# Order of the last set-up steps in a two-layer graph kernel on eight cores: node list, own mask and third gather

## The chip, the cores and the metric

The kernel runs on all eight cores of one Trainium2 chip. Each core runs the same program on its own share of the nodes and no core waits for another. The metric is the device time of the slowest core, in microseconds (us), where less is better. Cores 0 to 3 are one die and cores 4 to 7 the other.

## The reference

A graph of 4096 nodes with 128 features has a dense adjacency matrix of 0 and 1 (int32) in which few entries are set. Two layers follow one another, each with a residual and a layer norm:

```
a    = (adj == 1)
x1   = layernorm(x + (a @ x / sum(a, 1)) @ W0.T + b0)
Wh   = x1 @ W1 ; f1 = Wh @ a1 ; f2 = Wh @ a2
e    = where(adj > 0, leaky_relu(f1[:, None] + f2[None, :], 0.2), -9e15)
out  = layernorm(x1 + elu(softmax(e, axis=1) @ Wh))
```

A node has only some neighbours, so the 512 nodes of one core need x1 for themselves and for the nodes that they reach. The kernel finds these nodes, makes a list of them, and fetches their rows by gather.

## The kernel before

Each core owns 512 nodes and works in three stages.

**Set-up** (up to about 50 us). SyncE's queue loads x (`xt`) and then the columns of the adjacency matrix that belong to the own nodes, in eight groups of 512 nodes and 1 MB each (`own_t`), in the order 1, 2, ..., 7, 0, through five slots of the buffer `arena`. For every group but the last, VectorE and ScalarE find which nodes are reached (`find_reached`), VectorE turns the group into 0 and 1 in fp8 (`own_binary`), and TensorE adds the group into the sums of the own nodes (`own_group`, 16 matmuls). The last group, number 0, holds the own nodes themselves: ScalarE turns it into 0 and 1 in two steps (`own_binary_end`, lines 510 and 513), TensorE adds it (`own_group(NQ - 1)`), and VectorE makes the mask of the own nodes from it (line 982).

**The node list.** After the first two groups an early list of two chunks of 128 nodes is made, and GpSimd gathers their rows into `early_rec` while the rest of set-up runs. After the seventh group the whole list is made: `flag_nodes` (line 909 on), three small matmuls (`number_slots`), `place_nodes` on VectorE, which makes the operands `at_chunk`, `node_at` and, in four pieces, `at_row` (lines 925 to 950), `list_nodes` on TensorE (28 small matmuls, line 671), and `index_nodes` on VectorE (lines 957 and 959), which signals `index_ready`.

**Rounds.** Each chunk of 128 listed nodes is one round. GpSimd issues its gather in two parts, `rec_first` and `rec_rest` (lines 414 and 416; 128 rows of 4736 words, 2.4 MB in all), VectorE makes 0 and 1 from it (`binary`, lines 1027 to 1033), TensorE transposes that (line 731) and aggregates (line 745), ScalarE copies, and a chain of small steps ends in the scores and in the attention matmuls (line 763). There are twelve rounds here, and five slots for gathered chunks, so the gather of chunk k + 5 is issued in round k. Slots 0 and 1 are `early_rec`. Slots 2 to 4 lie in `arena`, over the slots of the own columns: their first gathers wait until VectorE, ScalarE and TensorE are through with what lies there. On GpSimd these waits are for `own01_ready`, `own01_end_ready` (ScalarE's last group), `xw_made` and `mask_ready` (the own mask).

Every engine runs its own instructions in the order in which the program gives them, and waits where a semaphore isn't yet high enough. The order of the steps around the change is that order, written out by hand. `index_ready` reaches 2 with the whole list; GpSimd, TensorE's first transposes and (by program order) VectorE's first round come after it. Two branches on GpSimd (`pool.If(n_early < k + 1)`) gather chunks 0 and 1 here if the early list did not hold them; in the profiled execution both had been gathered early, so both branches are passed over.

Of the kernel before, what the change touches and what calls it, by code (L numbers as in the profile page):

```python
# [39 lines left out]
NK = NT - OT  # L40
# [7 lines left out]
REC_SLOTS = 5  # L48
# [11 lines left out]
EARLY = 2  # L60
# [34 lines left out]
def build(nc, xt, own_t, x_own, rec_first, rec_rest, w0t, b0, w1_all, out):  # L95
    ctx = ExitStack()
    with ctx:
# [12 lines left out]
        def rec_in(k):  # L110

            s = k % REC_SLOTS
            return early_rec[:, s * REC:(s + 1) * REC] if s < EARLY else arena[:, (s - EARLY) * REC:(s - EARLY + 1) * REC]
# [225 lines left out]
        def there(tiles, count):  # L339

            return [c for c in tiles if c < OT + count]
# [45 lines left out]
        @block.gpsimd  # L387
        def _(pool):
            nc.gpsimd.memset(ident[:], 1.0).then_inc(filled, 1)
            nc.gpsimd.memset(before16[:], 1.0).then_inc(filled, 1)  # L390
            pool.wait_ge(filled, 2)
            nc.gpsimd.affine_select(out=ident[:], in_=ident[:], compare_op=ALU.is_equal, fill=0.0, base=0,
                                    pattern=[[-1, P]], channel_multiplier=1).then_inc(consts, 1)

            nc.gpsimd.affine_select(out=before16[:], in_=before16[:], compare_op=ALU.is_gt, fill=0.0, base=0,
                                    pattern=[[1, P]], channel_multiplier=-1).then_inc(consts, 1)
            nc.gpsimd.iota(iota_i, [[1, P]], base=0, channel_multiplier=0).then_inc(tables, 1)
            nc.gpsimd.iota(node_i[:].rearrange("p (q b) -> p q b", b=NB), [[GROUP, NQ - 1], [1, NB]], base=GROUP - CENTRE,
                           channel_multiplier=NB).then_inc(tables, 1)
            nc.gpsimd.iota(slot_no_i[:], [[P, NK]], base=0, channel_multiplier=1).then_inc(tables, 1)  # L400
            nc.gpsimd.memset(minus_half[:], -0.5).then_inc(norm_consts, 1)
            nc.gpsimd.memset(eps_col[:], EPS).then_inc(norm_consts, 1)

            def gather(k, index=index):

                s = k % REC_SLOTS
                if k >= REC_SLOTS:

                    pool.wait_ge(binned, 2 * (k - REC_SLOTS + 1))
                    pool.wait_ge(mask_ready, OT + k - REC_SLOTS + 1)  # L410
                    pool.wait_ge(xb_ready, k - REC_SLOTS + 1)
                bound = dict(bounds_check=N - 1, oob_is_err=False) if k >= REC_SLOTS else {}
                where = bass.IndirectOffsetOnAxis(ap=index[:, k:k + 1], axis=0)
                pool.indirect_dma_start(rec_in(k)[:, 0:REC_FIRST], None, rec_first[:, :], where, **bound).then_inc(  # L414
                    rec_landed[s], 16)
                pool.indirect_dma_start(rec_in(k)[:, REC_FIRST:REC], None, rec_rest[:, :], where, **bound).then_inc(  # L416
                    rest_landed[s], 16)

            def chain(c):

                pool.wait_ge(vare_ready, c + 1)
                if c >= OT:
                    pool.wait_ge(wh_copied, c - OT + 1)
                nc.gpsimd.tensor_tensor(rstd[:, c % OT:c % OT + 1], vare[:, c % OT:c % OT + 1], minus_half[:, 0:1],  # L424
                                        ALU.pow).then_inc(rstd_ready, 1)


            def first_gathers():
                pool.wait_ge(norm_consts, 2)
                pool.wait_ge(small_landed, 16)  # L430
                pool.wait_ge(b_rows_ready, 1)
                nc.gpsimd.tensor_tensor(xb_own[:], x_own_sb[:], b_rows[:].rearrange("p (t f) -> p t f", t=1).to_broadcast(
                    [P, OT, F]), ALU.add).then_inc(xb_own_ready, 1)
                pool.wait_ge(early_counted, 1)
                pool.wait_ge(index_ready, 1)
                n_early = pool.value_load(early_chunks[0:1, 0:1], min_val=0, max_val=EARLY_GROUPS * NB)
                for k in range(EARLY):
                    with pool.If(n_early > k):
                        pool.wait_ge(own_landed[(NQ - 3) % IN_SLOTS], 16 * ((NQ - 3) // IN_SLOTS + 1))
                        gather(k, early_index)  # L440
                pool.wait_ge(index_ready, 2)
                for k in range(EARLY):
                    with pool.If(n_early < k + 1):
                        gather(k)

                pool.wait_ge(own01_ready, NQ - 1)
                pool.wait_ge(own01_end_ready, 1)
                pool.wait_ge(xw_made, NQ)
                pool.wait_ge(mask_ready, OT)
                for k in range(EARLY, REC_SLOTS):  # L450
                    gather(k)

            def round_of(r, count, n):
                if r < count:
                    pool.wait_ge(rec_landed[r % REC_SLOTS], 16 * (r // REC_SLOTS + 1))
                    if r >= 2:
                        pool.wait_ge(y_ready, OT + r - 1)
                    nc.gpsimd.tensor_tensor(xb[:, r % 2], rec_in(r)[:, OWN:OWN + F].bitcast(F32), b_rows[:],  # L458
                                            ALU.add).then_inc(xb_ready, 1)
                for c in there(sums_of(r), count):  # L460
                    chain(c)
                if r < count and r + REC_SLOTS < LEAST:
                    gather(r + REC_SLOTS)
                elif r < count and r + REC_SLOTS < NK:
                    with pool.If(n > r + REC_SLOTS):
                        gather(r + REC_SLOTS)

            def last_scale(done):

                pool.wait_ge(moments2_ready, done + 1)  # L470
                nc.gpsimd.tensor_tensor(vare2, moments2[:, :, 1], eps_col[:], ALU.add).then_inc(vare2_ready, 1)
                pool.wait_ge(vare2_ready, done + 1)
                nc.gpsimd.tensor_tensor(rstd2, vare2, minus_half[:], ALU.pow).then_inc(rstd2_ready, 1)

            def wide():
                pool.wait_ge(wide_known, 1)
                return pool.value_load(is_wide[0:1, 0:1], min_val=0, max_val=1)

            rounds(pool, mybir.EngineType.Pool, round_of, lambda: last_scale(0), wide, lambda n: last_scale(1), first_gathers)
# [150 lines left out]
        def _(pe):  # L630
# [44 lines left out]
            def own_part():  # L675
                pe.wait_ge(w_landed, 16)
                for q in range(XW_BANKS - 1):
                    project_group(q)
                    if q == 1:
                        pe.wait_ge(w1_landed, 16)  # L680
                        nc.tensor.matmul(wa_ps, w1t_sb, a_sb, start=True, stop=True).then_inc(wa_made, 1)
                        pe.wait_ge(b_landed, 16)
                        pe.wait_ge(ones_ready, 1)
                        nc.tensor.matmul(b_rows_ps, ones[0:1, :], b0_sb[:], start=True, stop=True).then_inc(b_rows_made, 1)
                pe.wait_ge(x_top_ready, 2)
                nc.tensor.matmul(bound_ps, x_top_rows, w0_abs, start=True, stop=True).then_inc(bound_made, 1)
                pe.wait_ge(consts, 2)
                for q in range(XW_BANKS - 1, NQ):
                    project_group(q)
                pe.wait_ge(w1_ready, 1)  # L690
                pe.wait_ge(b_rows_ready, 1)
                for i in range(NQ - 1):
                    if i == EARLY_GROUPS - 1:
                        number_slots(0, EARLY_GROUPS * NB)
                    elif i == EARLY_GROUPS:
                        list_nodes(0, EARLY_GROUPS * NB, EARLY)
                    elif i == NQ - 2:
                        number_slots(1, NK)
                    own_group(i)
                own_group(NQ - 1)  # L700
                list_nodes(1, NK, NK)

            def chain_turn(c):

# [134 lines left out]
        def _(dve):  # L839
# [123 lines left out]
            def own_part():  # L963
# [4 lines left out]
                for i in range(NQ - 1):  # L968
# [8 lines left out]
                    if i == EARLY_GROUPS:  # L977
                        index_nodes(0, EARLY)

                flag_nodes(1, NK)  # L980
                dve.wait_ge(own_landed[(NQ - 1) % IN_SLOTS], 16 * ((NQ - 1) // IN_SLOTS + 1))
                nc.vector.tensor_scalar(mask[:, 0:OT, :].rearrange("p t i -> p (t i)"),
                                        own_in[:, (NQ - 1) % IN_SLOTS].rearrange("p b i -> p (b i)"), 0.0, None,
                                        ALU.is_gt, saturate=False).then_inc(mask_ready, OT)
                place_nodes(1, NK, NK)
                index_nodes(1, NK)
                dve.wait_ge(at_step, 4)

# [265 lines left out]
```

## Time and profile before

| | |
|---|---|
| three runs | 153.2, 153.89, 159.63 us; median 153.89 us |
| profiled execution, its own time | 154.19 us |
| its span on the slowest core (core 3) | 152.4 us |
| shares of the span, core 3 | PE 77%, VectorE 78%, ScalarE 46%, GpSimd 41% busy |
| moved by DMA, core 3 | 38.8 MB, mean 254 GB/s over the span |

Between the span and the profiled execution's time lie 1.8 us in which nothing is recorded. An engine's busy time leaves out register, branch and DMA-issuing work, so "idle" in a row can be time spent on those. In rows of the timeline the columns are start, time, engine, line, operation, output and inputs, count, and in brackets the idle time ahead of it and what ended it. In rows of the windows they are the stretch and its length, the busy time (and instructions) of PE, its weight loads, VectorE, ScalarE and GpSimd, then TensorE's granted clock as a share of full speed, the share of the DMA engines that were busy, and the GB/s that they moved.

### The profile page before, as it was taken

How to read it: one execution, taken by the hardware profiler on the slowest of the kernel's cores; microseconds unless marked ns; L12 is line 12 of the kernel's file. 1: busy time of each engine (PE TensorE's matmuls, PEld its weight loads, DVE VectorE, ACT ScalarE, POOL GpSimd, SP SyncE). 2: the span in 40 equal slices, each digit the busy share in tenths (PEclk: the TensorE clock that was granted, in tenths of full speed). 3: DMA queues.
4: the chain of work that ended last, by engine and by line, in shares of the span. 5: the costliest groups of instructions: out<-in, count | busy, mean ns of one | idle time of the engine just before them, and what ended most of it. 6: DMA issues, size and time to landing. Idle time of an engine off the chain costs nothing.

```text
span 152.4 us, 2747 instructions; the slowest of 8 cores (146.6 to 152.4 us)
## 1 busy us (share of the span) xinstructions
PE 116.7 (77%) x905; PEld 101.1 (66%) x905; DVE 118.2 (78%) x302; ACT 69.8 (46%) x190; POOL 62.8 (41%) x68
## 2 busy tenths in 40 slices
PE   0092699888839299979299599999999899995700
PEld 0092599667628177868288487989988889984600
DVE  5149599899792799999673879969797989817792
ACT  3000499776660021565335555664264343645411
POOL 4000300018500678899886097985504033411011
PEclk9998558999986758999869789999999999999975
DMA  2999999999999859999999999999999950000001
GB/s 80 244 276 325 361 327 329 337 329 320 292 299 316 331 160 294 275 296 331 310 340 337 341 322 354 318 343 309 359 349 340 329 224 6 0 0 0 0 2 69
DMA packets 5928, 38.78 MB, mean 254 GB/s; under 512 B 845, under 2 KB 1358, under 8 KB 1998
## 3 DMA queue, kind: packets, MB, share of 16 engines
q0 software_dynamic: 3456, 27.32, 54.5%
q1 hardware_dynamic: 2160, 10.95, 22.4%
q10 hardware_dynamic: 290, 0.26, 0.5%
q8 instruction: 9, 0.15, 0.4%
q14 instruction: 13, 0.11, 0.3%
HBM read 40.04 MB, written 0.26 MB: 264 GB/s over the span
## 4 chain that ended last, share of the span: by engine, by line
DMA 31%; PE 21%; POOL 17%; issue 13%; DVE 9%; ACT 6%; SPq 1%; POOLq 1%; DVEq 0%; ACTq 0%
DMA arena<-rec_rest,index 17%; DMA arena<-xt 7%; POOL arena L414 6%; DMA arena<-own_t 6%; PE ps L745 6%; PE ps L638 4%; PE ps L652 3%; POOL xb L458 3%; PE ps L763 3%; POOL arena L416 3%; POOL early_rec L416 2%; PE ps L731 2%; ACT a L510 1%; ACT own L513 1%; PE ps L671 1%
## 5 line engine op out<-in xcount | busy, mean ns | idle before, releaser
L745 PE MATMUL ps<-xparts,a01t 128*128 128x257 f16 x384 | 52.4, 289 | 2.5 <-ACT a01t L553 2.3
L745 PEld LDWEIGHTS ps<-xparts,a01t 128*128 128x128 fp8e5 x384 | 39.4, 103 | 10.1 <-issue 3.2
L424 POOL TENSOR_TENSOR rstd<-vare,minus_half 128x1 f32<-128x1 f32 x16 | 19.6, 1226 | 32.1 <-DVE vare L1015 32.1
L553 ACT ACTIVATE a01t<-ps 128x512 f32<-128x512 f32 x24 | 13.8, 598 | 23.5 <-PE ps L731 23.3
L731 PE MATMUL ps<-ident,a 128*128 128x128 f32 x96 | 15.1, 292 | 6.7 <-DVE a L1033 4.3
L652 PE MATMUL ps<-xparts,own 128*128 128x257 f16 x128 | 16.9, 290 | 4.4 <-ACT own L513 2.7
L638 PE MATMUL ps<-w0t_sb,arena 128*128 128x128 f32 x64 | 12.8, 383 | 8.6 <-DMA arena<-xt 7.4
L638 PEld LDWEIGHTS ps<-w0t_sb,arena 128*128 128x128 f32 x64 | 12.2, 293 | 9.0 <-issue 8.9
L652 PEld LDWEIGHTS ps<-xparts,own 128*128 128x128 fp8e5 x128 | 12.7, 103 | 7.6 <-ACT own L513 3.0
L731 PEld LDWEIGHTS ps<-ident,a 128*128 128x128 f32 x96 | 11.5, 149 | 8.3 <-DVE a L1033 5.8
L414 POOL DMA_INDIRECT arena<-rec_first,index x6 | 11.1, 1848 | 11.5 <-issue 11.5
L503 ACT ACTIVATE a<-arena 128x512 int8<-128x512 int32 x21 | 13.0, 628 | 3.5 <-DMA arena<-own_t 3.5
L1033 DVE TENSOR_SCALAR a<-arena 128x2048 fp8e5<-128x2048 int32 x6 | 8.3, 1389 | 5.5 <-DMA arena<-rec_rest,index 5.5
L562 ACT ACTIVATE weights<-e_rows,e2s 128x512 f32<-128x512 f32 (+1 forms) x16 | 12.3, 802 | 0.2
L763 PE MATMUL ps<-whs,weights 128*128 128x129 f32 x96 | 12.1, 276 | 0.2 <-DVE weights L1080 0.2
L1068 DVE SCALAR_TENSOR_TENSOR weights<-weights,e2s,mask 128x512 f32<-128x512 f32 (+1 forms) x12 | 8.6, 740 | 4.1 <-ACT weights L562 4.0
L763 PEld LDWEIGHTS ps<-whs,weights 128*128 128x128 f32 x96 | 11.3, 192 | 0.4 <-DVE weights L1080 0.4
L534 ACT ACTIVATE x1t<-ps 128x128 f32<-128x128 f32 x16 | 4.4, 278 | 15.2 <-PE ps L712 14.5
L538 ACT ACTIVATE e2s<-ps,rstd 128x2 f32<-128x2 f32 x16 | 4.2, 263 | 13.7 <-PE ps L718 12.0
L414 POOL DMA_INDIRECT early_rec<-rec_first,early_index x2 | 3.3, 1630 | 17.0 <-DMA arena<-own_t 16.7
L862 DVE TENSOR_REDUCE x_top<-arena 128x1 f32<-128x1024 f32 x4 | 4.8, 1217 | 5.6 <-issue 5.4
L895 DVE TENSOR_SCALAR own<-arena 128x2048 int8<-128x2048 int32 x7 | 8.8, 1253 | 0.0
(138 smaller groups left out, 210.0 us busy)
## 6 DMA issues: line engine op xcount, KB each, us to landing
arena<-own_t SPq DMA_DIRECT2D x8, 1024.0 KB, 17.1
arena<-xt SPq DMA_DIRECT2D x4, 512.0 KB, 8.9
x_own_sb<-x_own SPq DMA_DIRECT2D x1, 256.0 KB, 10.5
w_all_sb<-w_all ACTq DMA_DIRECT2D x1, 129.0 KB, 4.2
out<-arena SPq DMA_DIRECT2D x1, 128.0 KB, 1.8
out<-arena ACTq DMA_DIRECT2D x1, 128.0 KB, 2.0
arena<-rec_first,index POOLq DMA_INDIRECT x6
arena<-rec_rest,index POOLq DMA_INDIRECT x6, 23.6
```

Source lines behind the costliest of these rows:

```text
L414: pool.indirect_dma_start(rec_in(k)[:, 0:REC_FIRST], None, rec_first[:, :], where, **bound).then_inc(rec_landed[s], 16)
L424: nc.gpsimd.tensor_tensor(rstd[:, c % OT:c % OT + 1], vare[:, c % OT:c % OT + 1], minus_half[:, 0:1], ALU.pow).then_inc(rstd_ready, 1)
L503: nc.scalar.activation(junk[:, b], own_in[:, i % IN_SLOTS, b], ACT.Relu, accum_out=reach[:, (q - 1) * NB + b:(q - 1) * NB + b + 1]).then_i ...
L553: nc.scalar.activation(a01t[:, k % 2, half * N // 8:(half + 1) * N // 8].bitcast(F32), ps[:, 2 + half, :], ACT.Copy).then_inc(copied, 1)
L562: nc.scalar.activation(weight[:, c % 2, cols], e1_rows[:, cols], ACT.Relu, bias=e2a_minus[:, c:c + 1], scale=e2[:, c:c + 1]).then_inc(weig ...
L638: mm = nc.tensor.matmul(ps[:, XW_BANK + q % XW_BANKS, b * F:(b + 1) * F], xt_sb[:, (q * NB + b) * P:(q * NB + b + 1) * P], w0t_sb[:], star ...
L652: mm = nc.tensor.matmul(ps[:, OWN_BANKS[c], 0:XW], own01[:, q * NB + b, c * P:(c + 1) * P].bitcast(F8), xparts[:, q * NB + b, :], start=(i ...
L731: mm = nc.tensor.transpose(ps[:, 2 + half, j * P:(j + 1) * P], words[:, j * P:(j + 1) * P], ident[:])
L745: mm = nc.tensor.matmul(ps[:, 4 + k % 2, 0:XW], a01t_tiles[:, k % 2, q, :, b], xparts[:, q * NB + b, :], start=(q == 0 and b == 0), stop=( ...
L763: mm = nc.tensor.matmul(att_ps(t), prob_of(c)[:, t * P:(t + 1) * P], whs[:, c, :], start=(c == first and t % ATT == 0), stop=(c == last), ...
L895: nc.vector.tensor_scalar(own01[:, q * NB:(q + 1) * NB, :].rearrange("p b i -> p (b i)"), own_in[:, i % IN_SLOTS].rearrange("p b i -> p (b ...
L1068: nc.vector.scalar_tensor_tensor(prob_of(c)[:, cols], weight[:, c % 2, cols], e2a[:, c:c + 1], mask[:, c, cols], ALU.add, ALU.mult).then_i ...
```

## The change

Three steps change places, and nothing is added or taken away. TensorE makes the whole node list ahead of the matmuls of the last group of own columns, not behind them. VectorE makes the own mask behind the operands of the list, not ahead of them. GpSimd waits for the own columns and the mask first, then issues the third gather (chunk 2), and only then comes to the two branches of the first two chunks; the gathers of chunks 3 and 4 follow.

```diff
@@ GpSimd, first_gathers
                 pool.wait_ge(index_ready, 2)
-                for k in range(EARLY):
-                    with pool.If(n_early < k + 1):
-                        gather(k)
-
                 pool.wait_ge(own01_ready, NQ - 1)
                 pool.wait_ge(own01_end_ready, 1)
                 pool.wait_ge(xw_made, NQ)
                 pool.wait_ge(mask_ready, OT)
-                for k in range(EARLY, REC_SLOTS):
+                gather(EARLY)
+                for k in range(EARLY):
+                    with pool.If(n_early < k + 1):
+                        gather(k)
+                for k in range(EARLY + 1, REC_SLOTS):
                     gather(k)
@@ TensorE, own_part
-                own_group(NQ - 1)
                 list_nodes(1, NK, NK)
+                own_group(NQ - 1)
@@ VectorE, own_part
                 flag_nodes(1, NK)
+                place_nodes(1, NK, NK)
                 dve.wait_ge(own_landed[(NQ - 1) % IN_SLOTS], 16 * ((NQ - 1) // IN_SLOTS + 1))
                 nc.vector.tensor_scalar(mask[:, 0:OT, :].rearrange("p t i -> p (t i)"),
                                         own_in[:, (NQ - 1) % IN_SLOTS].rearrange("p b i -> p (b i)"), 0.0, None,
                                         ALU.is_gt, saturate=False).then_inc(mask_ready, OT)
-                place_nodes(1, NK, NK)
                 index_nodes(1, NK)
```

## Rows read from the trace of the kernel before

**Rows 1.** Span and mean granted TensorE clock of each core.
```profile
core 0: 149.1 us, clock 0.912
core 1: 151.4 us, clock 0.891
core 2: 148.9 us, clock 0.902
core 3: 152.4 us, clock 0.893
core 4: 152.2 us, clock 0.925
core 5: 146.6 us, clock 0.920
core 6: 147.6 us, clock 0.924
core 7: 150.1 us, clock 0.902
```
**Rows 2.** The page's slices of the span (3.8 us each), core 3.
```profile
GB/s 80 244 276 325 361 327 329 337 329 320 292 299 316 331 160 294 275 296 331 310 340 337 341 322 354 318 343 309 359 349 340 329 224 6 0 0 0 0 2 69
```
**Rows 3.** The chain that ended last on core 3: start us, us, what.
```profile
91.50 26.48 DMA arena<-rec_rest,index
...
118.01 1.24 DVE a L1033
```
**Rows 4.** Timeline of core 3 from the end of flagging to the third gather.
```profile
39.38 0.19 DVE L915 TENSOR_TENSOR flag_before<-flag_cum,flag 128x28 f16<-128x28 f16 x1
...
40.38 1.23 DVE L982 TENSOR_SCALAR mask<-arena 128x2048 fp8e5<-128x2048 int32 x1 [0.81 <-DMA arena<-own_t]
41.53 0.18 DVE L925 TENSOR_TENSOR slot<-ps,far 128x28 int32<-128x28 f32 x1
...
43.51 3.31 DVE L949 TENSOR_TENSOR weights<-a01t,slot_parts 128x896 f16<-128x896 f16 x4
...
44.40 3.41 PE L652 MATMUL ps<-xparts,own 128*128 128x257 f16 x16 [2.72 <-ACT own L513]
...
47.60 1.94 PE L671 MATMUL ps<-weights 128*128 128x28 f16 x28
49.58 0.18 DVE L957 SCALAR_TENSOR_TENSOR index<-ps,beyond 128x23 uint32<-128x23 f32 x1 [2.75 <-PE ps L671]
...
50.58 1.23 DVE L1027 TENSOR_SCALAR a<-early_rec 128x2048 fp8e5<-128x2048 int32 x1 [0.75 <-issue]
51.06 2.40 POOL L414 DMA_INDIRECT arena<-rec_first,index  x1 [10.75 <-issue]
```
**Rows 5.** The same wait of VectorE for the list, cores 4 and 0.
```profile
50.37 0.18 DVE L957 SCALAR_TENSOR_TENSOR index<-ps,beyond 128x23 uint32<-128x23 f32 x1 [2.96 <-PE ps L671]
...
46.66 0.18 DVE L957 SCALAR_TENSOR_TENSOR index<-ps,beyond 128x23 uint32<-128x23 f32 x1 [0.89 <-PE ps L671]
```
**Rows 6.** Windows of core 3: around the hole, and the rounds after it.
```profile
core 3: us, PE busy (x) PEld busy (x) DVE busy (x) ACT busy (x) POOL busy (x), PEclk, DMA share, GB/s
...
52.00:58.00 6.00, 5.58 (x26) 4.03 (x27) 5.72 (x19) 1.19 (x2) 4.92 (x5) 0.50 0.65 210
58.00:117.00 59.00, 52.85 (x430) 46.19 (x429) 49.17 (x120) 29.14 (x88) 41.17 (x38) 0.94 0.99 326
```
**Rows 7.** Windows around the hole, cores 4, 5, 1 and 0 in this order.
```profile
51.00:57.00 6.00, 3.94 (x17) 2.92 (x18) 5.42 (x16) 1.19 (x2) 4.32 (x3) 0.50 0.29 93
...
51.00:57.00 6.00, 6.00 (x39) 4.76 (x38) 5.72 (x19) 0.60 (x1) 5.15 (x4) 0.68 0.95 362
...
50.00:55.00 5.00, 3.93 (x17) 2.93 (x18) 4.79 (x16) 1.20 (x2) 4.19 (x4) 0.51 0.38 120
...
50.00:57.00 7.00, 6.59 (x42) 5.25 (x42) 6.72 (x22) 1.19 (x2) 5.78 (x5) 0.67 1.01 401
```
**Rows 8.** Core 7 in round 3: TensorE's wait, and its clock after it.
```profile
72.05 0.66 PE L731 MATMUL ps<-ident,a 128*128 128x128 f32 x4 [2.15 <-DVE a L1033]
...
74.00:76.00 2.00, 2.00 (x12) 1.61 (x11) 1.93 (x6) 0.60 (x1) 1.29 (x1) 0.50 0.98 322
```

More of the change, by code:

```diff
@@ L699, in own_part @@
                     own_group(i)
+                list_nodes(1, NK, NK)
                 own_group(NQ - 1)
-                list_nodes(1, NK, NK)
             def chain_turn(c):
```

## The prediction

> **What bounds the kernel now.** I read the cores first. The time is the slowest core's, and the cores differ: 3, 4 and 1 take 151.4 to 152.4 us, the other five 146.6 to 150.1 [rows 1]. A change counts only through what it does to the slow ones, and no further than the next core, which is core 7 at 150.1. Then the slices of the page: data moves at some 330 GB/s from 12 us on until about 122 us, with one slice at 160, near 53 to 57 us [rows 2]. From 58 to 117 us the DMA engines of core 3 are 99% busy at 326 GB/s, while TensorE is busy for 52.85 of 59 us [rows 6]. So transfers set the pace of the rounds, with TensorE not far behind. The chain that ended last says the same: the second part of a gather is awaited until 118.01 us, and from there work follows work to the end [rows 3]. From that landing to the end of the span core 3 needs 152.4 - 118.0 = 34.4 us, and I take this stretch as fixed. A transfer stage that is always busy ends earlier only if bytes move where none move now: the hole is the one thing to win there.
>
> The timeline shows how the hole comes about. On core 3 VectorE has the last operand of the list ready at 43.51 + 3.31 = 46.82. TensorE has begun the last own group at 44.40, which at the granted 1.2 GHz takes 3.41 us, and only then come the 28 list matmuls, from 47.60 to 49.54. VectorE stands for 2.75 us for them, writes the indices from 49.58 on, and the third gather is issued at 51.06 [rows 4]. By then GpSimd has long met its other waits: the group's 0 and 1 were there at 44.40 and the mask at 41.61. The two early gathers run dry before the third delivers, and in 52 to 58 us only 210 GB/s move [rows 6]. Set against 326 that is 6 x 116 = 0.70 MB, or 2.1 us of transfer. Core 4: 6 x (326 - 93) = 1.40 MB, 4.3 us. Core 1: 5 x (326 - 120) = 1.03 MB, 3.2 us [rows 7]. The three cores with the hole are the three slowest.
>
> **VectorE's order.** Its flags end at 39.57, the numbering matmuls need some 0.4 us (I allow this; 0.8 would do no harm that reaches the end), so placing starts near 39.95 where it now starts at 41.53. It takes 46.82 - 41.53 = 5.29 us and ends at 45.25. The mask (1.23 us) follows to 46.5; its group landed by 40.38, so the wait for that landing (0.81 us now) is gone [rows 4]. Sum for the indices: 46.5 in place of 49.58, 3.1 us earlier. What the move of the mask costs is that GpSimd now gets it at 46.5 and not at 41.61. It would gate the gather only if the indices came first, and on VectorE they come behind it by program order, so the cost is nothing.
>
> **TensorE's order.** The list matmuls now follow the four pieces of `at_row`, 0.83 us each, and seven matmuls of a piece take 1.94 / 4 = 0.49 us even at 1.2 GHz. The last seven end near 45.25 + 0.5 = 45.75, under the mask. If they were late, VectorE would stand with the index write behind it, and GpSimd and the first round behind that; the cover is 0.7 us wide. The own group starts at 45.8 and not at 44.40. It ends at 49.2 if it takes 3.41 us, and near 47.8 if it runs at 2.4 GHz, for which half the duration is a bound. The first round's binary starts at 50.58 - 3.1 = 47.5 and its first half is there at 48.7, so TensorE can start to transpose between 48.7 and 49.2; the group costs 0.5 us at most. The sums of the own nodes are wanted only after VectorE's three steps of round 0 (some 2.7 us), at about 50.2, and are ready by then. Price at the end: nothing; if the cover went, 0.5 us of a head start of 3.1.
>
> **GpSimd's order.** The third gather follows the indices: 51.06 - 3.1 = 48.0. The branches that it no longer passes are worth between 0 and the whole 1.3 us from the end of the indices (49.76) to the issue; a transition of VectorE between the same points costs 0.75 [rows 4]. I take 0.4, hence 47.6. Behind the gather the two branches now hold up those of chunks 3 and 4 by the same amount. That is free while chunk 2 alone gives 2.4 MB, over 7 us of transfer. The first part of the gather took 2.40 us to issue, and beside the first round's binary it will again. SyncE's queue has issued its last column load long before and isn't passed.
>
> **The hole.** Now issue at 51.06 leads to a full stream again at about 55.5. With the issue 3.4 us earlier this is 52.1, just where the early gathers run out. The hole of core 3 closes whole. On core 4 the wait for the list is 2.96 us [rows 5], its gain about 3.7 to 4.1 us against a hole of 4.3, and up to 1 us of it may stay, as on core 1 up to 0.4. On core 0 VectorE waits for the list only 0.89 us [rows 5] and there is no hole, so there is no gain either.
>
> **The other side of the pair.** While core 4 moved 93 GB/s, core 5 moved 362; while core 1 moved 120, core 0 moved 401 [rows 7]. Above 326 the latter is 7 x 75 = 0.53 MB, 1.6 us that core 0 loses if its neighbour's hole closes. The Trainium skill, HBM Reference, section Specifications (TRN2), has the two cores of a domain share its bandwidth and a core alone reach more than its share, about 425 GB/s. The trace agrees as far as core 0's 401 goes. By that rule a closed hole is worth only the pair's loss, not the core's own.
>
> **The sum.** Core 3: 152.4 - 2.1 = 150.3. Core 4: 152.2 - 3.3 to 4.3 = 147.9 to 148.9. Core 1: 151.4 - 2.8 to 3.2 = 148.2 to 148.6. Core 0: 149.1 + 0 to 1.6, middle 149.9. Core 7 stays at 150.1, as nothing on it changes that the end can see. The slowest is core 3 or 7 at 150.3, and I add 0.1 for the highest of several close ones: 150.4, 2.0 us less than now. The head start of 3.1 us that the engines get is counted at nothing, since the transfers pace what follows. Against the profiled execution, 154.19 - 2.0 = 152.2; the median of the runs lies 0.3 us under it, so 151.9 us.
>
> **Rivals.** (a) The pair takes most of it. If core 3's gain is only its share of the pair's loss, some half, it ends at 151.4; core 0 with its full 1.6 would end at 150.7. That gives 1.0 us less or nothing: 152.9 to 153.9. For it speaks core 0's 401 GB/s; against it that the slow cores' landing at 118 is their own, and that a neighbour's surplus is smaller than the hole beside it in both pairs that I read. (b) The head start carries too. If TensorE, at 90% busy in the rounds, is what really ends last, then 3.1 us less on core 3, 3.7 on core 4, and 0.9 on cores without a hole: 149.3 on core 3, 149.2 on core 7, and 150.5 to 151.0 for the time. For it: cores 5 and 6, which begin early and have no hole, end at 146.6 and 147.6 [rows 1]. Against it: core 7, also without a hole, ends at 150.1. (c) Slower. TensorE starts earlier, the third and fourth chunks land no earlier where there was no hole, and so it stands longer in round 3. On core 7 a wait of 2.15 us there is followed by a clock of 1.2 GHz at 74 to 76 us [rows 8], and core 7 ends 2.5 us behind its pair's core 6. If core 0, pushed to 150.7 by its neighbour, falls into the same, it ends at 150.7 + 2.5 = 153.2, 0.8 over the slowest now: 154.7. [...] Against it: core 3 has that dip already and can't lose it twice. (d) The change doesn't do what it says, because something else holds the third gather. The rows leave no candidate that comes later than 46.5, so I give it no chance of its own.
>
> **The numbers.** Forecast 0.48, with 151.2 to 152.7 as its own range; (a) 0.20; (b) 0.22; (c) 0.10. Two per cent is about what a measurement of this kernel can tell from no change, that is below 150.8 and above 157.0. Faster takes nearly all of (b) and the edge of the forecast: 0.22. Slower takes the worst half of (c), where more than one core falls into the dip: 0.04. Same: 0.74. The range has to reach into (b) and over (a) to the middle of (c): 150.3 to 154.4.
>
> **What the profile after would show.** VectorE's mask between the last `at_row` and the index write, with no wait for the list of over 0.2 us; the third gather near 47.6 on core 3; no window under 300 GB/s between 46 and 60 us there, and no more windows near 400 on cores 0 and 5; the landing that ends last near 116; spans closer together, none above 151. I am wrong if the hole closes and the last landing doesn't move (a), if spans of cores without a hole fall as well (b), or if a new stretch at half clock stands in rounds 3 to 5 of a core that had none (c).

## The result, and the profile after

The changed kernel takes 152.33 us (median of 9 runs, 151.5 to 152.92) against 153.89 us before; the ratio is 0.9866 with a 95% interval of 0.9835 to 0.9897. It is faster by 1.3% by this ratio and by 1.0% by the two medians, inside the 2% below which the prediction called a change "same", and 0.4 us above the 151.9 us that were predicted. Ratios and mean spans, here and below, leave out the runs in which the cores of one die ran slow, a state that either kernel can fall into. The profiled execution took 152.16 us against 154.19, and the span of its slowest core 150.4 us against 152.4.

The cores first, each with its span and granted clock.

```profile
core 0: 149.0 us, clock 0.953
core 1: 150.4 us, clock 0.911
core 2: 149.3 us, clock 0.924
core 3: 148.2 us, clock 0.888
core 4: 147.8 us, clock 0.945
core 5: 148.7 us, clock 0.967
core 6: 149.4 us, clock 0.889
core 7: 147.3 us, clock 0.982
```

Against [rows 1] the two slowest cores gained over 4 us each, two of the fast ones, 5 and 6, lost about 2, and the spread shrank from 5.8 us to 3.1. The mean of the eight spans fell from 149.8 to 148.8 us. The slices of the page, here of core 1, have no hole any more, where [rows 2] had 160 in the fifteenth:

```profile
GB/s 142 235 284 346 325 333 344 342 338 333 319 335 330 352 322 351 326 322 327 346 319 346 308 344 346 332 320 346 325 310 352 245 117 20 0 0 0 0 2 70
```

The timeline of core 3 shows the new order, against [rows 4].

```profile
38.46 0.17 DVE L915 TENSOR_TENSOR flag_before<-flag_cum,flag 128x28 f16<-128x28 f16 x1
...
38.96 0.18 DVE L925 TENSOR_TENSOR slot<-ps,far 128x28 int32<-128x28 f32 x1 [0.32 <-PE ps L663]
40.95 3.43 DVE L949 TENSOR_TENSOR weights<-a01t,slot_parts 128x896 f16<-128x896 f16 x4
44.22 1.22 DVE L983 TENSOR_SCALAR mask<-arena 128x2048 fp8e5<-128x2048 int32 x1
44.44 0.64 PE L671 MATMUL ps<-weights 128*128 128x28 f16 x7 [0.20 <-DVE weights L949]
44.91 3.60 PE L652 MATMUL ps<-xparts,own 128*128 128x257 f16 x16
45.35 0.17 DVE L957 SCALAR_TENSOR_TENSOR index<-ps,beyond 128x23 uint32<-128x23 f32 x1
...
45.44 0.15 DVE L959 TENSOR_SCALAR index<-ps 128x5 uint32<-128x5 f32 x1
46.12 1.23 DVE L1027 TENSOR_SCALAR a<-early_rec 128x2048 fp8e5<-128x2048 int32 x1 [0.53 <-issue]
46.24 2.75 POOL L414 DMA_INDIRECT arena<-rec_first,index  x1 [7.35 <-DVE index L959]
```

From the end of the flags (38.63) to the end of the indices (45.59) 6.96 us pass, where it was 49.83 - 39.57 = 10.26 before. The last seven list matmuls end at 45.08, under the mask, and VectorE no longer waits for the list. On all eight cores this stretch is now 6.9 to 7.0 us. Before it was 7.5 to 11.2, since the list stood behind the own group, which took 1.97 us on four cores and 2.7 to 3.6 on the other four, as TensorE's clock happened to be.

The windows of the hole, core 3 as in [rows 6], then cores 4, 5, 1 and 0 as in [rows 7]:

```profile
core 3: us, PE busy (x) PEld busy (x) DVE busy (x) ACT busy (x) POOL busy (x), PEclk, DMA share, GB/s
52.00:58.00 6.00, 5.13 (x45) 4.24 (x43) 5.79 (x18) 1.47 (x3) 5.43 (x6) 1.00 1.00 332
58.00:117.00 59.00, 53.01 (x433) 46.68 (x432) 48.68 (x117) 30.04 (x90) 38.35 (x36) 0.94 0.99 333
...
51.00:57.00 6.00, 5.07 (x44) 4.11 (x42) 5.72 (x17) 1.20 (x3) 5.07 (x5) 1.00 1.00 346
...
51.00:57.00 6.00, 4.70 (x39) 3.61 (x38) 5.76 (x18) 0.91 (x3) 5.12 (x4) 1.00 1.00 323
...
50.00:55.00 5.00, 3.17 (x27) 2.38 (x26) 4.37 (x12) 0.60 (x1) 4.19 (x4) 1.00 1.02 350
...
50.00:57.00 7.00, 5.62 (x47) 4.38 (x46) 6.65 (x22) 1.68 (x4) 5.77 (x5) 1.00 1.00 333
```

Last column: cores 3, 4 and 1 move 332, 346 and 350 GB/s where it was 210, 93 and 120, and cores 5 and 0 fell from 362 and 401 to 323 and 333. What they had taken of their neighbours' idle share they no longer get. The chain of core 3, as in [rows 3], has its late landing 5.6 us earlier:

```profile
86.49 25.86 DMA arena<-rec_rest,index
...
112.38 1.24 DVE a L1033
```

### The profile page after: what moved, and what is told of

Same layout as the page of the kernel before. It is cut to its first block, busy times and chain, and to the rows that moved or that the text cites. A ratio compares the mean times of both kernels' runs of the same rounds, so it can differ in the third digit from the quotient of the medians.

```text
span 150.4 us, 2747 instructions; the slowest of 8 cores (147.3 to 150.4 us)
## 1 busy us (share of the span) xinstructions
PE 116.4 (77%) x905; PEld 100.3 (67%) x905; DVE 117.4 (78%) x302; ACT 69.9 (46%) x190; POOL 59.2 (39%) x68
## 4 chain that ended last, share of the span: by engine, by line
DMA 37%; DVE 24%; issue 14%; PE 13%; POOL 5%; ACT 3%; SPq 2%; POOLq 0%; DVEq 0%; ACTq 0%
DMA early_rec<-rec_rest,index 20%; DMA arena<-rec_rest,index 12%; DMA arena<-xt 6%; PE ps L745 5%; PE ps L763 4%; DVE own L895 4%; DVE xparts L888 4%; DVE weights L949 3%; DVE reach L902 3%; SPq L357 2%; POOL arena L416 1%; POOL xb L458 1%; POOL arena L414 1%; PE ps L731 1%; DVE a L1033 1%
## 5 line engine op out<-in xcount | busy, mean ns | idle before, releaser
L745 PE MATMUL ps<-xparts,a01t 128*128 128x257 f16 x384 | 51.6, 285 | 1.7 <-ACT a01t L553 1.7
L424 POOL TENSOR_TENSOR rstd<-vare,minus_half 128x1 f32<-128x1 f32 x16 | 15.4, 972 | 37.5 <-DVE vare L1015 37.5
L731 PE MATMUL ps<-ident,a 128*128 128x128 f32 x96 | 15.7, 292 | 8.3 <-DVE a L1033 7.8
L652 PE MATMUL ps<-xparts,own 128*128 128x257 f16 x128 | 16.1, 281 | 1.7 <-DVE own L895 1.7
L638 PEld LDWEIGHTS ps<-w0t_sb,arena 128*128 128x128 f32 x64 | 11.6, 279 | 8.0 <-issue 8.0
L763 PE MATMUL ps<-whs,weights 128*128 128x129 f32 x96 | 13.3, 296 | 0.0
L414 POOL DMA_INDIRECT arena<-rec_first,index x6 | 9.8, 1628 | 7.8 <-DVE index L959 6.9
L763 PEld LDWEIGHTS ps<-whs,weights 128*128 128x128 f32 x96 | 12.8, 213 | 0.0
L1033 DVE TENSOR_SCALAR a<-arena 128x2048 fp8e5<-128x2048 int32 x6 | 7.4, 1236 | 6.6 <-DMA arena<-rec_rest,index 6.6
L1033 DVE TENSOR_SCALAR a<-early_rec 128x2048 fp8e5<-128x2048 int32 x6 | 7.6, 1260 | 5.3 <-DMA early_rec<-rec_rest,index 4.7
```

Source lines behind the costliest of these rows:

```text
L638: mm = nc.tensor.matmul(ps[:, XW_BANK + q % XW_BANKS, b * F:(b + 1) * F], xt_sb[:, (q * NB + b) * P:(q * NB + b + 1) * P], w0t_sb[:], star ...
L652: mm = nc.tensor.matmul(ps[:, OWN_BANKS[c], 0:XW], own01[:, q * NB + b, c * P:(c + 1) * P].bitcast(F8), xparts[:, q * NB + b, :], start=(i ...
L731: mm = nc.tensor.transpose(ps[:, 2 + half, j * P:(j + 1) * P], words[:, j * P:(j + 1) * P], ident[:])
L745: mm = nc.tensor.matmul(ps[:, 4 + k % 2, 0:XW], a01t_tiles[:, k % 2, q, :, b], xparts[:, q * NB + b, :], start=(q == 0 and b == 0), stop=( ...
L763: mm = nc.tensor.matmul(att_ps(t), prob_of(c)[:, t * P:(t + 1) * P], whs[:, c, :], start=(c == first and t % ATT == 0), stop=(c == last), ...
L1033: nc.vector.tensor_scalar(a01[:, k % 2, HALF:N].bitcast(F8), adj[:, HALF:N], 1.0, -1.0, ALU.is_equal, ALU.mult, saturate=False).then_inc(b ...
```

## The experiments

The theory is that the time falls because the third gather comes before the early ones run dry (the hole). Its main rival is the engines' head start of some 3 us in the rounds (rival b). Ten runs were made, two of them of the changed kernel again, each timed beside the kernel before on the same chip. The first four shared a chip on which the kernel before takes 154.49 us, the next four one with 156.1, the last two one with 153.67; so only ratios are compared. To tell effects of half a per cent, two more numbers are used. One is the change of the mean of the eight spans over the timed runs, against the kernel before on that chip: its standard error is 0.1 to 0.3 us, that of the slowest core's span 0.2 to 0.5. The other is what the profiled execution failed to move between 44 and 64 us, (330 GB/s minus the window's GB/s) x 20 us, as a mean over the cores. Before it is 0.45 MB a core, after 0.05. It comes from one execution of each kernel, and the 0.45 from the first chip alone.

**TensorE's part alone** (`pe_only`).

```diff
-                own_group(NQ - 1)
                 list_nodes(1, NK, NK)
+                own_group(NQ - 1)
```

> The kernel before with TensorE's part of the change alone: the whole list ahead of the last own group, VectorE and GpSimd as before. The operands of the list still end where they did (46.82 us on core 3, rows 4), so the list ends some 0.5 us later and the indices come near 47.4 and not at 49.58: 2.2 us earlier on core 3, 2.4 on core 4, 0.4 on core 0. If the hole in the transfers is what counts, the third gather near 48.9 on core 3 leaves little of it and the time falls by 1.2 to 1.8 us: ratio 0.988 to 0.992. If the head start of the rounds is what counts, it falls by all of 2.2: 0.986.

Measured: 0.9923 (0.9882 to 0.9964), mean span -0.83 us, 0.27 MB not moved. On core 3:

```profile
47.05 0.64 PE L671 MATMUL ps<-weights 128*128 128x28 f16 x7 [0.18 <-DVE weights L949]
...
47.72 0.18 DVE L957 SCALAR_TENSOR_TENSOR index<-ps,beyond 128x23 uint32<-128x23 f32 x1 [0.73 <-PE ps L671]
48.73 1.23 DVE L1027 TENSOR_SCALAR a<-early_rec 128x2048 fp8e5<-128x2048 int32 x1 [0.75 <-issue]
49.20 2.40 POOL L414 DMA_INDIRECT arena<-rec_first,index  x1 [9.73 <-issue]
```

VectorE waits 0.73 us for the list and not 2.75, the gather comes at 49.20, and a part of the hole stays (240 GB/s in 51 to 57 us on that core). The gain is smaller than the full head start's (0.986, outside the interval) and at the edge of what the hole was to give (0.988 to 0.992).

**VectorE's part alone** (`dve_only`).

```diff
                 flag_nodes(1, NK)
+                place_nodes(1, NK, NK)
                 (wait for the last own group, own mask)
-                place_nodes(1, NK, NK)
```

> The kernel before with VectorE's part alone: the mask behind the operands of the list. On core 3 the list still has to wait for the own group (until 47.6), so indices and gather stay where they are and VectorE stands about 1 us longer for the list. All theories: no change, ratio 0.998 to 1.002. A ratio over 1.005 would say that the later mask costs something by itself.

Measured: 0.997 (0.9932 to 1.0009), mean span -0.03 us, 0.46 MB not moved. The later mask costs nothing and the earlier operands bring nothing, because the list waits behind the own group. On core 6:

```profile
44.77 3.33 PE L652 MATMUL ps<-xparts,own 128*128 128x257 f16 x16 [3.14 <-ACT own L513]
47.93 1.91 PE L671 MATMUL ps<-weights 128*128 128x28 f16 x28
49.88 0.18 DVE L957 SCALAR_TENSOR_TENSOR index<-ps,beyond 128x23 uint32<-128x23 f32 x1 [3.67 <-PE ps L671]
```

The wait grew to 3.67 us: VectorE is early and stands.

**GpSimd's part alone** (`pool_only`).

```diff
                 pool.wait_ge(index_ready, 2)
-                (the two branches)
                 (the four waits)
-                for k in range(EARLY, REC_SLOTS):
+                gather(EARLY)
+                (the two branches)
+                for k in range(EARLY + 1, REC_SLOTS):
                     gather(k)
```

> The kernel before with GpSimd's part alone: the third gather ahead of the two branches. From the end of the indices to the third gather 1.3 us pass before; without the branches 0.65 to 0.9. If the hole counts, 0.4 to 0.65 us less: ratio 0.996 to 0.998. If the head start of the rounds counts, nothing: 1.000.

Measured: 0.9936 (0.9901 to 0.9971), mean span -0.90 us, 0.21 MB not moved. This is more than either theory had. The rows of core 3:

```profile
47.30 0.15 DVE L959 TENSOR_SCALAR index<-ps 128x5 uint32<-128x5 f32 x1
47.72 1.83 POOL L414 DMA_INDIRECT arena<-rec_first,index  x1 [6.26 <-DVE index L959]
48.21 1.23 DVE L1027 TENSOR_SCALAR a<-early_rec 128x2048 fp8e5<-128x2048 int32 x1 [0.75 <-issue]
```

From the end of the indices (47.45) to the gather 0.27 us pass, against 51.06 - 49.83 = 1.23 before: the two branches, passed over, cost 1.0 us here and not 0.4. The gather now also begins ahead of the first binary, and its first part is through 2.1 us after the indices, against 53.46 - 49.83 = 3.6. Its second part gains less: it is through 51.77 - 47.45 = 4.3 us after them, against 54.66 - 49.83 = 4.8. The 0.21 MB flatter the order a little, since in this execution the own group took 1.97 us on six cores and before on four. Why the mean span gains as much as 0.9 us is not shown in full.

**TensorE's and VectorE's parts together** (`pe_dve`): the changed kernel with GpSimd's old order.

```diff
                 pool.wait_ge(index_ready, 2)
-                (the four waits, gather(EARLY))
                 (the two branches)
+                (the four waits, gather(EARLY))
```

> The changed kernel without GpSimd's part: TensorE's and VectorE's parts together, the branches ahead of the third gather as before. The third gather comes 0.4 to 0.65 us later than in the whole change, still some 3 us earlier than before. If the hole counts it is closed but for under 0.5 us: ratio 0.987 to 0.990. If the head start counts, 0.987 as the whole change.

Measured: 0.988 (0.9844 to 0.9917), mean span -1.12 us, 0.15 MB not moved. That is the whole change within what can be told. The third gather begins 1.22 us after the indices, against 0.65 in the changed kernel, but its first part is through 3.4 us after them in both, on every core. Three parts worth 0.8, 0 and 0.9 us alone give 1.1 together: each fills the same hole, and it fills but once.

**The hole put back, the head start kept** (`late_gather`). GpSimd has its old order in the changed kernel, with one more wait. No part of the computation is left out.

```diff
                 pool.wait_ge(mask_ready, OT)
+                pool.wait_ge(copied_first, 1)
                 for k in range(EARLY, REC_SLOTS):
                     gather(k)
```

> The changed kernel with the hole put back and the head start kept: GpSimd passes the branches first and then also waits for ScalarE's first copy of round 0 (done at 50.0 us on core 3 of the changed kernel) before it issues the third gather. That is about 3.8 us later than in the changed kernel, as far behind the end of flagging as before. If the hole is the cause: no gain left, ratio 0.996 to 1.003, and windows of about 210 GB/s on core 3 and lower again. If the head start of the rounds is the cause: 0.986 to 0.989.

Measured: 1.0005 (0.9967 to 1.0043), mean span +0.06 us, 0.52 MB not moved. Round 0 begins as early as in the changed kernel (46.79 on core 0, where it was 46.84), the third gather does not, and the window is low again. All rows are of core 0:

```profile
46.79 1.23 DVE L1028 TENSOR_SCALAR a<-early_rec 128x2048 fp8e5<-128x2048 int32 x1 [0.52 <-issue]
51.49 0.94 POOL L414 DMA_INDIRECT arena<-rec_first,index  x1 [11.46 <-ACT a01t L554]
...
52.00:58.00 6.00, 5.13 (x45) 4.29 (x44) 5.76 (x18) 1.47 (x3) 5.03 (x4) 1.00 0.71 230
```

All of the gain is gone though rounds 0 and 1 have their head start. This alone does not refute rival (b), because the later rounds wait for the late gathers (in round 2 of core 0 VectorE stands 1.17 us for the first part and 1.54 for the second). As a mean of the cores round 0 begins at 46.8 us here and in the changed kernel on the same chip (`after_again`), but round 3 at 68.7 against 67.7. What it shows is that a head start without the early gather is worth nothing. The next experiment takes the head start away and leaves the gather.

**The gather kept, the head start taken away** (`late_rounds`).

```diff
                 index_nodes(1, NK)
+                for first in range(0, NK, LIST_TILES):
+                    t = slice(first, first + LIST_TILES)
+                    nc.vector.tensor_tensor(at_row[:, :, t], number[:, :, t],
+                                            row_of(slot_parts[:, 0, t], P), ALU.is_equal)
```

> The changed kernel with the gather kept and the head start taken away: VectorE makes the four pieces of at_row once more between the indices and round 0 (4 x 0.83 = 3.3 us of work with no reader), so round 0 begins about where it did before while the third gather is issued early. If the hole is the cause: the gain stays, ratio 0.986 to 0.990. If the head start is the cause: 0.998 to 1.003. If the extra VectorE work slows the gather's issue itself, the trace shows it as a longer rec_first row.

Measured: 0.9935 (0.9893 to 0.9976), mean span -0.96 us, 0.19 MB not moved; the changed kernel beside it 0.9888 (0.9828 to 0.9949), -1.12 us. By the slowest core alone the two can't be told apart, and the ratio lies above the 0.986 to 0.990 that the theory of the hole named, but the 0.998 that the head start named as its least lies outside the interval. By the mean of the spans 0.96 of 1.12 us stays with the head start gone. On core 3:

```profile
46.68 1.61 POOL L414 DMA_INDIRECT arena<-rec_first,index  x1 [6.55 <-DVE index L959]
...
49.10 1.22 DVE L1030 TENSOR_SCALAR a<-early_rec 128x2048 fp8e5<-128x2048 int32 x1
```

As a mean of the cores round 0 begins at 49.5 us, 2.7 later than in `after_again`. Round 3 is still 1.8 us behind (69.5 against 67.7), round 4 only 0.2 (75.4 against 75.2): the transfers flow on and the rounds catch up with them. With `pool_only`, which gains 0.90 us with no head start either, this is what refutes rival (b). One thing was not kept equal: the first part of the third gather is through 2.3 us after the indices and not 3.4, with another step of VectorE beside it (its row is 1.61 us long, in the changed kernel 2.75).

**The hole made wider** (`more_hole`): the kernel before with one more wait.

```diff
                 pool.wait_ge(mask_ready, OT)
+                pool.wait_ge(copied_last, 1)
                 for k in range(EARLY, REC_SLOTS):
```

> The kernel before with the hole made wider: GpSimd also waits for ScalarE's second copy of round 0 before the third gather, so that it is issued near 55.3 and not at 51.06 us on core 3, about 4.1 us later on every core. Now both cores of every pair stand still at once and none can take the other's share. If transfers set the end, the time grows by 3.5 to 4.1 us, ratio 1.023 to 1.027. If the rounds have slack there, by under 1 us: below 1.007.

Measured: 1.0263 (1.0191 to 1.0334), mean span +3.06 us, 1.38 MB not moved. Core 3, where the gather came at 54.43:

```profile
52.00:58.00 6.00, 6.00 (x34) 4.60 (x35) 5.72 (x18) 0.69 (x2) 3.30 (x2) 0.60 0.14 39
```

Each us of transfer lost there is a us at the end, within 0.3 us, here where the gather was held back on both cores of every pair.

**The changed kernel again** (`after_again`, beside the last three).

> The changed kernel as it is, beside the other three on the same chip, so that they can be held against it and not only against the kernel before: ratio 0.985 to 0.989 by all theories.

Measured: 0.9888 (0.9828 to 0.9949), mean span -1.12 us, 0.11 MB not moved.

**One wait moved, in search of a faster version** (`index_last`), beside the changed kernel (`after_third`).

```diff
-                pool.wait_ge(index_ready, 2)
                 pool.wait_ge(own01_ready, NQ - 1)
                 pool.wait_ge(own01_end_ready, 1)
                 pool.wait_ge(xw_made, NQ)
                 pool.wait_ge(mask_ready, OT)
+                pool.wait_ge(index_ready, 2)
```

> The changed kernel with one wait moved on GpSimd: index_ready last of the five waits ahead of the third gather, not first. Where the gather's first part was begun after the first binary of round 0 it took 2.75 us, where it was begun ahead of it 1.82. If the four passed waits cost what lies between the index write and the gather (0.65 us against 0.3 to 0.4), the gather begins ahead of the binary and its first part is through over 1 us earlier. The hole is closed already, so by the theory of the hole nothing comes of it: ratio to the kernel before as the changed kernel's, within 0.003 of it, that is 0.985 to 0.991. If the issue of gathers still counted, 0.980 to 0.984.

> The changed kernel once more, on the same chip as the one with the moved wait: ratio 0.986 to 0.990.

Measured: 0.9896 (0.9824 to 0.9968) and 0.9894 (0.9822 to 0.9967), mean spans -0.95 and -0.80 us, 0.09 and 0.11 MB not moved. The gather did not get ahead of the binary. On core 3 of `index_last`:

```profile
46.39 1.23 DVE L1027 TENSOR_SCALAR a<-early_rec 128x2048 fp8e5<-128x2048 int32 x1 [0.52 <-issue]
46.67 2.59 POOL L414 DMA_INDIRECT arena<-rec_first,index  x1 [7.47 <-DVE index L959]
```

It began 0.28 us behind it and ended 1.64 us after it, as in the changed kernel. From the end of the indices to its start 0.80 us pass, more than the 0.65 of the changed kernel, so the four waits cost nothing where they stood. This run therefore does not test what a still earlier gather would bring. No version beat the changed kernel.

The ten runs follow in one table, ordered by what was not moved. The second column tells when the first part of the third gather was issued, in us behind the end of the flags, as a mean of the cores; it is 12.53 before and 10.33 after. The last column is (MB - 0.45) / 0.33, the change in us that the bytes alone give at 330 GB/s.

| kernel | first part issued, us | MB not moved | mean span, us | by the bytes, us |
|---|---|---|---|---|
| index_last | 10.22 | 0.09 | -0.95 | -1.1 |
| after_again | 10.26 | 0.11 | -1.12 | -1.0 |
| after_third | 10.25 | 0.11 | -0.80 | -1.0 |
| pe_dve | 10.35 | 0.15 | -1.12 | -0.9 |
| late_rounds | 9.24 | 0.19 | -0.96 | -0.8 |
| pool_only | 10.44 | 0.21 | -0.90 | -0.7 |
| pe_only | 11.61 | 0.27 | -0.83 | -0.5 |
| dve_only | 12.21 | 0.46 | -0.03 | 0.0 |
| late_gather | 12.75 | 0.52 | +0.06 | +0.2 |
| more_hole | 15.85 | 1.38 | +3.06 | +2.8 |

The bytes come from one profiled execution of each and the spans from several, and still no pair differs by more than 0.3 us. No expectation on record counts with this window and this rate, so the table describes the runs and is not a forecast that came true.

## Why the prediction was right or wrong

**What bounds the kernel: right, and shown.** A hole in the transfers at the end of the set-up is paid in full, within 0.3 us, at the end of the kernel. `late_gather`, `more_hole` and the table show it in both directions.

**VectorE's and TensorE's order: right.** The indices were forecast 3.1 us earlier on core 3. Counted from the end of the flags they came 10.26 - 6.96 = 3.3 earlier. The numbering matmuls took 0.33 us of the 0.4 allowed, the mask hid the last list matmuls, and the own group ran at 1.2 GHz (granted 0.50 in 45.0 to 48.5 us) for 3.60 us, with the transposes right behind it at 48.31, as the upper bound had it. That the later mask costs nothing is `dve_only`.

**GpSimd's order: wrong in size.** The branches were taken at 0.4 us out of bounds of 0 and 1.3; alone their move took 1.0 us out, in the whole change 0.57 (1.22 in `pe_dve` to 0.65). There it brought no earlier end of the issue: the first part of the gather is through 3.4 us behind the indices with either order. The sum did not depend on it: the hole was closed either way, as `pe_dve` shows.

**The hole: right in place, too careful for what stays.** Up to 1 us was to stay on core 4 and 0.4 on core 1; their windows show 346 and 350 GB/s and nothing left.

**The pair: right in kind, mis-sized for single cores.** The sum had core 3 at 150.3, core 4 at 147.9 to 148.9, core 1 at 148.2 to 148.6, core 0 at 149.9 and core 7 unmoved at 150.1. Measured in the profiled execution: 148.2, 147.8, 150.4, 149.0 and 147.3, and core 5, to which the sum gave nothing, lost 2.1. Three things were missed. One core's own missing bytes are not its own loss or gain. The hole does not belong to cores 1, 3 and 4: with the gather as late as before, the lowest rates in 44 to 64 us of `dve_only` were those of cores 6 and 4 (268 and 273 GB/s), and core 3 had 324. And which core is slowest changes from execution to execution: in the nine runs of the changed kernel every core has a mean span between 148.3 and 149.5 us while single ones lie between 146.7 and 151.2. The stretch from the late landing to the end, taken as fixed at 34.4 us, was 148.2 - 112.4 = 35.8 on core 3. What held is the total: 2.0 us were forecast for the slowest span, and it was 152.4 - 150.4 = 2.0. By the medians it was 153.89 - 152.33 = 1.6. That the single cores' errors, of up to 2.8 us (core 7), cancelled in it is partly luck. The reading that carries it is the mean: before, 0.45 MB a core not moved, after 0.05, which is 0.40 / 0.33 = 1.2 us, and the mean span fell by 1.0 us between the two profiled executions, by 1.12 in `after_again` and by 0.80 in `after_third`.

**The rivals.** (a) The pair takes most of it: its mechanism is there (cores 5 and 0 lost their 362 and 401 GB/s), but no more than the surplus. (b) The head start carries: refuted by `late_rounds` and `pool_only`, which gain 0.96 and 0.90 us of mean span without one. (c) A new dip to half clock: the sign that the prediction named did appear. Core 6 was granted full clock in all of 66 to 90 us before; after, it has a dip at 66 to 68 us (granted 0.50), behind a wait of TensorE of 1.95 us for VectorE's 0 and 1, and one at 82 to 86 (0.54 and 0.61), in its round 5, and it ends at 149.4 where it was 147.6. The clock rows of its page, before and after, in slices of 3.7 us:

```profile
PEclk9997559999998579999999999999999999999975
...
PEclk9998557999995699978999599999999999998775
```

Core 7 had two such dips before and none after, and ended at 147.3 where it was 150.1. In 66 to 90 us all cores together have eight dips before and eight after, spread otherwise over the cores. So (c) is right for a single core and wrong for the kernel: no core passed the old slowest, and the mean clock over the runs did not fall on either chip where both kernels ran side by side (0.923 before and 0.925 after on the second, 0.927 and 0.927 on the third). That the dips are what moved cores 6 and 7 is not shown. (d) There was nothing else that held the gather.

## What to carry to other kernels

Where the transfers are the bound, look for the stretch in which the queue runs dry, count the bytes that did not move as a mean over all cores, and divide by the rate: looked at afterwards, this gives the change within 0.3 us in ten runs, while sums for single cores missed by up to 2.8 us. Several ways to bring the same transfer forward do not add up once the queue no longer runs dry. On an engine that works in order, place the short step that others wait for ahead of the long one that they don't, above all where the long one's duration varies with the clock.

## What the runs showed of the hardware

**A gather's issue and a VectorE step beside it.** The first part of the third gather took 0.94 us to issue with no such step beside it (`late_gather`), 1.83 where it began 0.5 us ahead of the first binary, and 2.18 to 2.75 on core 3 where it began behind it. In the last case it ended 1.64 to 1.65 us after the binary did in four kernels: before 53.46 against 51.81, after 48.99 against 47.35, `pe_dve` 49.87 against 48.23, `index_last` 49.26 against 47.62, all on core 3, and by as much on all eight cores of the kernel before. It looks as if GpSimd got nowhere until the binary was through, though the same row took 1.91 us on one core of each repeat of the changed kernel, and ended 0.8 us after the binary there. Beside another long step of VectorE, the 3.32 us of `at_row` in `late_rounds`, the row took 1.61 us. No run took the binary's own form away, so the cause is not shown. The Trainium skill, SBUF — State Buffer, section SBUF: two separate sides, has VectorE and GpSimd hold a shared pair of ports exclusively during certain VectorE operations, which would fit these rows.

**Two branches that are passed over cost GpSimd 0.6 to 1.0 us.** Between the indices and the gather 1.23 us became 0.27 in `pool_only`, and 1.22 in `pe_dve` stand against 0.65 in the changed kernel. What makes the two differ is not shown.

**A core takes what its pair leaves.** Cores 0 and 5 reached 401 and 362 GB/s beside a neighbour in its hole and 333 and 323 with the hole closed.

**TensorE's clock.** Where round 0 followed the own group closely, core 3 was granted 2.4 GHz in all of 52 to 58 us (1.00), against 1.2 GHz before (0.50). By itself that brought nothing at the end: `late_gather` has the same 1.00 there on core 0 and no gain.
